# Computing each key feature tile at full width and storing it for both halves of the array

### What does this kernel compute?

```python
def _softmax_kernel(x, R):
    n = jnp.sqrt(jnp.sum(x * x, axis=-1, keepdims=True))
    x = x / jnp.maximum(n, 1e-06)
    p = jnp.einsum('...d,ed->...e', x, R)              # R: (32, 64)
    feats = jnp.concatenate([jnp.sin(p), jnp.cos(p)], axis=-1)
    return feats / math.sqrt(F)
...
q = q * cos + _rotate_half(q) * sin                     # 16 heads
k = k * cos + _rotate_half(k) * sin                     # 8 heads
k = jnp.repeat(k, rep, axis=1)
v = jnp.repeat(v, rep, axis=1)
qp = _softmax_kernel(q, rand_matrix)
kp = _softmax_kernel(k, rand_matrix)
kv = jnp.einsum('bhsf,bhsd->bsfd', kp, v)               # per token
out = jnp.einsum('bhsf,bsfd->bhsd', qp, kv)
```

### What does the change do?

Before, a k tile is one unit like a q tile: two matmuls, each with 64 columns of the feature weights, put the features of head 2n in rows 0 to 63 and those of head 2n+1 in rows 64 to 127 of a PSUM tile. After, a k tile is two units, one for each head: one matmul with all 128 columns of the feature weights (which repeat every 64) puts the features of the one head in both halves of the rows. There are 64 k units and 64 q units, 128 in all; the scratch tensor in DRAM has 8 k tiles and 8 q tiles for each block where it had 4 and 8. The k units of block 0 run two a slot in slots 6 to 9, and from slot 10 on every slot has one unit, the slots of v too. In the attention stage a tile of keys is loaded by one DMA over 128 partitions where two DMAs of 64 partitions read the same rows. The rest of the edits is the count of semaphores and buffers that follows.

```diff
@@ -241,7 +241,9 @@
     SWEEP = blocks * SLOTS
     ALL = 2 * SWEEP
     A_TILES = blocks * K_TILES
+    A_UNITS = 2 * A_TILES
     QK = A_TILES + blocks * Q_TILES
+    UNITS = A_UNITS + blocks * Q_TILES
     BATCH = 4
     BATCHES = QK // BATCH
     UNIT_LAG, SCALE_LAG = 2, 5
@@ -250,7 +252,7 @@
     MM_BANKS, STAGES, STACKS, SPREADS, RAWS = 3, 10, 3, 4, 4
     PIECES = 6 * KT
     STRIP = P // BATCH
-    assert K_TILES == TILES == BATCH and Q_TILES == SLOTS and ALL % MM_BANKS == 2
+    assert K_TILES == TILES == BATCH and Q_TILES == SLOTS and UNITS == 2 * A_UNITS and ALL % MM_BANKS == 2
 
     tiles = tokens // P
     SUB = GROUP // 2
@@ -422,7 +424,6 @@
         route_rank, route_list = route_ps[:, 32:32 + SURE_TILES], route_ps[:, 64:64 + sure // P]
         v_rows = v_scratch.rearrange("(b n t) (g d) -> b (t g) n d", n=GROUPS, t=GROUP, d=HEAD)
         feats = feat_scratch.rearrange("b u p n -> b p u n")
-        k_feats = feat_scratch.rearrange("b u (c d) n -> b d (u c) n", d=HEAD)
         x_rows = x.rearrange("(h n g) d -> n h g d", h=HEADS, g=GROUP // 2)
         out_rows = out.rearrange("(h n g) d -> n h g d", h=HEADS, g=GROUP // 2)
 
@@ -461,18 +462,19 @@
         def column_of(n):
             return Q_TILES + n % K_TILES if n < A_TILES else (n - A_TILES) % Q_TILES
 
-        def feature_of(n):
-
-            return feat_scratch[place_of(block_of(n)), n % K_TILES if n < A_TILES else K_TILES + (n - A_TILES) % Q_TILES]
-
-        def stage_of(e):
-
-            return (e + STAGES - SLOTS) % STAGES
+        def tile_of_unit(e):
+            return e // 2 if e < A_UNITS else A_TILES + e - A_UNITS
+
+        def units_through(n):
+
+            return 2 * (n + 1) if n < A_TILES else A_UNITS + n - A_TILES + 1
 
         def units_at(g):
 
-            n = tile_of(g - UNIT_LAG)
-            return () if n is None else (n,)
+            if 0 <= g - K_TILES - UNIT_LAG < K_TILES:
+                n = g - K_TILES - UNIT_LAG
+                return (2 * n, 2 * n + 1)
+            return (g - UNIT_LAG,) if SLOTS + UNIT_LAG <= g < ALL + UNIT_LAG else ()
 
         def front_at(g):
 
@@ -568,24 +570,26 @@
                     sp.dma_start(norm_scratch[q, 2 * j:2 * j + 2, :], inverse[j * STRIP:j * STRIP + 2, :]).then_inc(norm_stored, 16)
 
             def spread_norms(e):
-                sp.wait_ge(norm_stored, 16 * BATCH * (e // BATCH + 1))
+                n = tile_of_unit(e)
+                sp.wait_ge(norm_stored, 16 * BATCH * (n // BATCH + 1))
                 if e >= SPREADS:
                     sp.wait_ge(frac_done, e - SPREADS + 1)
                 for half in range(2):
-                    row = 2 * (e % BATCH) + half
-                    src = norm_scratch[e // BATCH, row:row + 1, :].to_broadcast([HEAD, TOK_BLOCK])
+                    row = 2 * (n % BATCH) + (e % 2 if e < A_UNITS else half)
+                    src = norm_scratch[n // BATCH, row:row + 1, :].to_broadcast([HEAD, TOK_BLOCK])
                     sp.dma_start(spread[e % SPREADS][half * HEAD:(half + 1) * HEAD, :], src).then_inc(spread_in[e % SPREADS], 16)
 
             def store_feature(e):
                 sp.wait_ge(sin_done, e + 1)
-                sp.dma_start(feature_of(e), stage[stage_of(e)][:]).then_inc(feat_stored[stage_of(e)], 16)
+                dst = feat_scratch[place_of(e // SLOTS), e // A_UNITS * KV_HEADS + e % SLOTS]
+                sp.dma_start(dst, stage[e % STAGES][:]).then_inc(feat_stored[e % STAGES], 16)
 
             def stored(e):
-                sp.wait_ge(feat_stored[stage_of(e)], 16 * (e // STAGES + 1))
+                sp.wait_ge(feat_stored[e % STAGES], 16 * (e // STAGES + 1))
 
             def load_block(bk, parts):
                 b, pairs, groups = bk % 2, Q_TILES // TILES, GROUPS // TILES
-                for e in range(A_TILES + bk * SLOTS, A_TILES + (bk + 1) * SLOTS):
+                for e in range(A_UNITS + bk * SLOTS, A_UNITS + (bk + 1) * SLOTS):
                     stored(e)
                 if bk == 0:
                     sp.wait_ge(mm_done, ALL - SLOTS)
@@ -597,27 +601,24 @@
                     sp.wait_ge(ctx_done, TILES * (bk - 1))
                 for part in parts:
                     u, n = slice(part * pairs, (part + 1) * pairs), slice(part * groups, (part + 1) * groups)
-                    src = feats[blocks - 1 - bk, :, K_TILES + part * pairs:K_TILES + (part + 1) * pairs, :]
+                    src = feats[blocks - 1 - bk, :, KV_HEADS + part * pairs:KV_HEADS + (part + 1) * pairs, :]
                     sp.dma_start(qf[b][:, u, :], src).then_inc(block_in[b], 16)
                     sp.dma_start(vg[b][:, n, :], v_rows[blocks - 1 - bk, :, n, :]).then_inc(block_in[b], 16)
 
             def load_k(t):
                 if t == 0:
                     sp.wait_ge(turned, blocks * TILES)
-                    for e in range(A_TILES - STAGES, A_TILES):
+                    for e in range(A_UNITS - STAGES, A_UNITS):
                         stored(e)
                 if t >= 2:
                     sp.wait_ge(k_laid, t - 1)
                 first = t % TILES * P
-
-                for half in range(2):
-                    src = k_feats[tile_at(t) // TILES, :, 0:KV_HEADS, first:first + P]
-                    sp.dma_start(kraw[t % 2][half * HEAD:(half + 1) * HEAD, :, :], src).then_inc(k_in[t % 2], 16)
+                sp.dma_start(kraw[t % 2][:], feats[tile_at(t) // TILES, :, 0:KV_HEADS, first:first + P]).then_inc(k_in[t % 2], 16)
 
             def load_x(t):
                 if t < 2:
                     for b in (2 * t, 2 * t + 1):
-                        stored(QK - 1 - (stage_of(QK - 1) - b) % STAGES)
+                        stored(UNITS - 1 - (UNITS - 1 - b) % STAGES)
                 elif t < XR:
                     sp.wait_ge(roped, QK)
                 else:
@@ -698,7 +699,7 @@
                 if t == 2 * TILES:
                     sp.wait_ge(roped, QK)
                     sp.wait_ge(norm_done, BATCHES)
-                    sp.wait_ge(frac_done, QK)
+                    sp.wait_ge(frac_done, UNITS)
                     sure_route.load(sp, order_masks, token_ids, count_up, SURE_AT)
                 if 1 <= t <= XR:
                     load_x(t - 1)
@@ -727,7 +728,7 @@
             def scale(e):
                 pool.wait_ge(drained, e + 1)
                 pool.wait_ge(spread_in[e % SPREADS], 32 * (e // SPREADS + 1))
-                nc.gpsimd.tensor_tensor(stage[stage_of(e)][:], stage[stage_of(e)][:], spread[e % SPREADS][:], ALU.mult).then_inc(scaled, 1)
+                nc.gpsimd.tensor_tensor(stage[e % STAGES][:], stage[e % STAGES][:], spread[e % SPREADS][:], ALU.mult).then_inc(scaled, 1)
 
             def scale_of(t):
                 pool.wait_ge(measured1, 3 * t + 3)
@@ -818,7 +819,7 @@
                 dve.wait_ge(cs_in[cs_b], 32 * cs_count(bb))
                 dve.wait_ge(squared, n + 1)
                 if n >= STACKS:
-                    dve.wait_ge(p_done, n - STACKS + 1)
+                    dve.wait_ge(p_done, units_through(n - STACKS))
                 for j in range(2):
                     rows = slice(j * HEAD, (j + 1) * HEAD)
                     for c in range(2):
@@ -835,7 +836,7 @@
                 nc.vector.tensor_scalar(inv, inv, 1e6, 0.15915494309189535, ALU.min, ALU.mult).then_inc(bounded, 1)
 
             def fraction(e):
-                t, w = stage[stage_of(e)], spread[e % SPREADS]
+                t, w = stage[e % STAGES], spread[e % SPREADS]
                 dve.wait_ge(scaled, e + 1)
                 nc.vector.tensor_scalar(w[:], t[:], phases[:, 0:1], ROUND, ALU.add, ALU.add).then_inc(whole_done, 1)
                 dve.wait_ge(whole_done, e + 1)
@@ -845,7 +846,7 @@
             def late_slots():
 
                 rope(ALL - 1, QK - 1)
-                dve.wait_ge(p_done, QK - 1)
+                dve.wait_ge(p_done, units_through(QK - 2))
                 for c in range(SUBS):
                     context_low(0, c)
                 for i in pieces_at(ALL):
@@ -1026,12 +1027,12 @@
             def drain(e):
                 act.wait_ge(p_done, e + 1)
                 if e >= STAGES:
-                    act.wait_ge(feat_stored[stage_of(e)], 16 * (e // STAGES))
-                nc.scalar.activation(stage[stage_of(e)][:], pair_ps[e % 2][:], ACT.Copy).then_inc(drained, 1)
+                    act.wait_ge(feat_stored[e % STAGES], 16 * (e // STAGES))
+                nc.scalar.activation(stage[e % STAGES][:], pair_ps[e % 2][:], ACT.Copy).then_inc(drained, 1)
 
             def sine(e):
                 act.wait_ge(frac_done, e + 1)
-                nc.scalar.activation(stage[stage_of(e)][:], stage[stage_of(e)][:], ACT.Sin, bias=phases[:, 1:2],
+                nc.scalar.activation(stage[e % STAGES][:], stage[e % STAGES][:], ACT.Sin, bias=phases[:, 1:2],
                                      scale=-TURN).then_inc(sin_done, 1)
 
             def slot(g):
@@ -1062,7 +1063,7 @@
```

(20 more changed lines are left out.)

### Where does the old version spend its time?

The page is one execution under the profiler, slowest core; times in us unless marked ns, Lnnn a source line. Parts: engine busy times, 40 slices in busy tenths (PEclk is TensorE's granted clock), DMA queues, the critical chain, the costliest instruction groups (busy, mean ns, idle before and its releaser), DMA issues.

```text
span 2866.2 us, 41091 instructions
## 1 busy us (share of the span) xinstructions
PE 2762.7 (96%) x15924; PEld 2160.4 (75%) x15924; DVE 1651.9 (58%) x2443; ACT 807.1 (28%) x1050; POOL 409.9 (14%) x463
## 2 busy tenths in 40 slices
PE   7999999999999799999599999999999999999997
PEld 6777776666666688887478878888887888888885
DVE  7776766776778566679444444444463444444444
ACT  3322223343345223332322212122142122112112
POOL 1111110112111333433400010000021000000003
PEclk9999999999999899999799999999999999999998
DMA  6564522445465887784421121111144111111112
GB/s 226 174 214 157 178 88 97 150 154 178 148 181 164 195 189 174 168 179 112 160 68 52 52 61 65 44 51 51 44 125 140 44 51 51 44 51 51 44 44 59
DMA packets 216211, 320.90 MB, mean 112 GB/s; under 512 B 50624, under 2 KB 116800, under 8 KB 216064
## 3 DMA queue, kind: packets, MB, share of 16 engines
q1 hardware_dynamic: 202928, 281.64, 33.7%
q0 software_dynamic: 7952, 27.81, 3.3%
q10 hardware_dynamic: 5184, 9.44, 1.0%
HBM read 234.51 MB, written 84.31 MB: 111 GB/s over the span
## 4 chain that ended last, share of the span: by engine, by line
PE 24%; issue 23%; DMA 1%; POOL 1%; ACT 1%; DVE 0%; SPq 0%; ACTq 0%; POOLq 0%; DVEq 0%
PE f_h_ps L1847 12%; PE f_o_ps L1869 12%; DMA f_raw<-in_w 1%; DMA out_x<-f_acc,chosen 0%; POOL out_x L1495 0%; PE f_h_ps L1808 0%; ACT f_w_hi L1703 0%; DVE f_w_lo L1574 0%; POOL out_x L1541 0%; POOL f_var_eps L1473 0%; POOL f_rows L1482 0%; POOL f_rstd L1477 0%; ACT f_act_out L1712 0%; ACT f_acc L1685 0%; PE f_o_ps L203 0%
## 5 line engine op out<-in xcount | busy, mean ns | idle before, releaser
L1586 DVE TENSOR_TENSOR f_acc<-f_o_ps,f_acc 128x512 f32<-128x512 f32 x512 | 345.8, 689 | 230.0 <-PE f_o_ps L1869 229.3
L1869 PE MATMUL f_o_ps<-f_w_hi,f_h_hi 128*128 128x512 f32 x1024 | 401.0, 392 | 12.7 <-DVE f_acc L1586 10.9
L1847 PE MATMUL f_h_ps<-f_xt_hi,f_w_hi 128*128 128x512 f32 x1024 | 401.4, 392 | 3.6 <-DVE f_xt_lo L1597 3.6
L1869 PE MATMUL f_o_ps<-f_w_lo,f_h_hi 128*128 128x512 f32 x1024 | 400.1, 391 | 0.0
L1869 PE MATMUL f_o_ps<-f_w_hi,f_h_lo 128*128 128x512 f32 x1024 | 400.0, 391 | 0.0
L1847 PE MATMUL f_h_ps<-f_xt_hi,f_w_lo 128*128 128x512 f32 x1024 | 399.0, 390 | 0.0
L1847 PE MATMUL f_h_ps<-f_xt_lo,f_w_hi 128*128 128x512 f32 x1024 | 399.0, 390 | 0.0
L1703 ACT ACTIVATE f_w_hi<-f_raw 128x1024 fp32r<-128x1024 f32 x128 | 135.2, 1056 | 878.4 <-DMA f_raw<-in_w 878.4
L825 DVE SCALAR_TENSOR_TENSOR p_stacked<-p_mm,p_bias,p_cs 64x512 f32<-64x512 f32 x384 | 287.8, 749 | 137.5 <-ACT p_squares L1020 70.1
L1574 DVE TENSOR_TENSOR f_w_lo<-f_raw,f_w_hi 128x1024 fp32r<-128x1024 f32 x128 | 156.3, 1221 | 333.9 <-ACT f_w_hi L1703 333.9
L1869 PEld LDWEIGHTS f_o_ps<-f_w_hi,f_h_hi 128*128 128x128 f32 x1024 | 193.2, 189 | 54.9 <-DVE f_acc L1586 12.2
(11 more groups left out here) (242 smaller groups left out, 4349.3 us busy)
## 6 DMA issues: line engine op xcount, KB each, us to landing
f_raw<-in_w SPq DMA_DIRECT2D x128, 512.0 KB
p_spread<-norm_scratch SPq DMA_DIRECT2D x192, 128.0 KB, 3.8
feat_scratch<-p_stage SPq DMA_DIRECT2D x96, 256.0 KB, 3.6
p_xt<-in_x SPq DMA_DIRECT2D x32, 512.0 KB, 4.1
m_kraw<-feat_scratch SPq DMA_DIRECT2D x64, 256.0 KB, 7.6
m_qf<-feat_scratch SPq DMA_DIRECT2D x32, 512.0 KB, 5.6
m_xr<-in_x SPq DMA_DIRECT2D x32, 512.0 KB, 8.0
out_x<-m_xr SPq DMA_DIRECT2D x32, 512.0 KB, 4.5
```

The source lines that it names most:

```text
L1586: nc.vector.tensor_tensor(acc[at], o_ps[j % O_BANKS][:], acc[at], ALU.add).then_inc(added, 1)
L1847: last = nc.tensor.matmul(h_ps[b][f][:], a, w, start=(k == 0 and t == 0), stop=(k == KT - 1 and t == 2))
L1869: last = nc.tensor.matmul(o_ps[j % O_BANKS][:], a, b, start=(f == 0 and t == 0), stop=(f == FT - 1 and t == 2))
```

### How long did it take before?

| what | value |
|---|---|
| time, median of 3 runs | 2870.07 us (2868.01 to 2873.22) |
| profiled execution: its own time / its span | 2868.01 us / 2866.2 us |
| mean granted TensorE clock | 0.985 |
| TensorE busy | 2762.7 us (96%) |
| VectorE busy | 1651.9 us (58%) |
| ScalarE busy | 807.1 us (28%) |
| GpSimd busy | 409.9 us (14%) |
| units in the projection slots | 96 (32 of k, 64 of q) |
| bytes moved by DMA | 320.90 MB, mean 112 GB/s |

### Faster or slower?

New time over old: 1.0064, so slower.

The changed kernel takes 2887.43 us (median of 4 runs, 2885.58 to 2892.88) against 2869.06 us of the kernel before (2868.01 to 2873.22): ratio 1.0064, 95% interval 1.0052 to 1.0077. It is 18 us slower, half of the 36 us that were forecast. The profiled executions have spans of 2882.9 and 2866.2 us, both at a mean granted clock of 0.985.

A forecast was written before the change was run, and what follows sets the result against it. The prediction took TensorE to bound the first 64 slots: 32 added k units at 1.10 us give +35 us, with 0 to 5 us of new waits and nothing back from key loads. It forecast 2906 us, range 2897 to 2918, slower at 0.95.

The forecast's parts named there:

- What bounds: First 64 slots: TensorE, busy 313.79 of 315 us, pays added work in full; other engines' additions cost nothing if they fit.
- The price of a unit: TensorE, first 64 slots: each full-width k unit costs what a pair costs, 1.10 us; 32 more units add 35 us.
- The sum: Whole kernel: 32 x 1.10 = +35 us on TensorE, 0 to 5 us of new waits, nothing back for key loads.
- New waits: Block 0 with its double k units: some 0 to 5 us of new waits may come.
- fits: VectorE, first 64 slots: about 42 us more over some 390 us, reaching its last-64-slot share, 255.90 of 350 us.
- Key loads: Attention stage: same bytes in half the DMAs, loaded two tiles ahead, so nothing given back.
- The other side: Full-width units cost 0.55 us, TensorE's sum stays, simpler key loads shorten the attention start: 2865 us; no separate chance given.

### Why was the prediction wrong in size?

**The main cause of the 18 us** is TensorE's work on the key features (a unit is the matmuls that make one tile of them): 32 pairs of 64-column matmuls at 1.20 us each became 64 full-width matmuls at 0.86 us each, 55.0 us in place of 38.4, so 16.6 us more on an engine that before was busy for 313.79 of 315 us there. With two full-width matmuls for each k tile put into the kernel before, and no other part of the change, it took 2888.81 us, ratio 1.0055; the whole change has 1.0064.

**What bounds: right in the main.** The forecast was that TensorE's added time in the first 64 slots is paid in full and the other engines' is not as long as it fits. With every second k unit cut to 32 of its 512 tokens, which puts TensorE's units at 35.2 us, below the 38.4 of before, and with all other additions kept, the ratio fell from 1.0064 to 1.0017. That it did not fall to 1 shows that the rest was hidden behind TensorE and not free.

**The price of a unit: the step that failed.** The forecast put the full-width matmul at the price of the pair, and that price at 1.10 us, for 32 x 1.10 = 35 us more. The pair's price was read up to the first product matmul behind it; the product matmul behind that one starts 0.34 us after it in place of 0.23, so the pair costs 1.20 us. And the full-width matmul does not cost the same: it costs 0.86 us. The forecast reasoned that a half of the columns is streamed for the same 512 columns of data as the whole, so both forms take the same. That holds inside a run of narrow matmuls: with each k unit made as a pair of 64-column matmuls, two pairs one behind the other cost 2.06 us, so the second adds 0.86 us, as a full-width matmul does. A pair that stands alone among 128-column matmuls has 0.34 us on top. That this is the price of changing to narrow columns and back, and not of the second matmul's instructions, is shown by one 64-column matmul alone, with no partner: it cost 1.19 us, and a kernel with such k units took 2900.13 us, ratio 1.0092. The Trainium skill, "TensorEngine Tiling (Array Packing)", section "Key Properties", says that a change of tiling mode drains TensorE; by that rule the unit that leaves the 128-column mode and comes back pays and the one that stays does not. The traces agree, with 1.19 us for the unit that leaves and 0.86 us for the one that stays.

**The sum after mending.** Units 16.6 us, longer waits for VectorE's rows 3.3 us, a wait for weights between the halves that is 0.6 us longer, and some 1.5 us from matmuls 0.43 us apart just behind it make 22 us; the first output matmul of the attention stage starts 21.0 us later. The span grew by 16.7 us only, as the rest of it took 1946.5 us where it had taken 1950.8. Of these 4.3 us, 0.8 lie ahead of the first feed-forward product and 3.5 behind it, where no keys are loaded. In one profiled execution each, the rest took 1946.5, 1947.1, 1947.8 and 1951.7 us in the kernels with one load for each key tile, and 1950.8, 1951.4, 1951.9 and 1952.7 us in those with two. The groups nearly part, so that the key loads have a share in it is not excluded, but most of the difference lies where they do not act, and its cause stays open.

**New waits: about right in size, wrong in where.** The forecast allowed 0 to 5 us in block 0. It was 3.3 us, of which one wait of 2.08 us stands right behind the slots of block 0 that have two k units each, and the rest is spread over five later blocks at 0.57 us each, in place of 0.2 to 0.3. The forecast let VectorE fit because its 256 us would be what it has in the last 64 slots, with TensorE never idle. But those slots last 350 us and the stretch of the first ones 315: the share rose to 0.81, above the 0.73 of the last 64 slots, so that comparison was no ground for "fits". The waits depend on how slow TensorE itself is: TensorE waits 15.4 us for the normalised rows in the changed kernel, 11.7 us with each k unit made as a pair, 21.2 us with every second k unit cut to 32 tokens. For the same reason dearer units did not cost their full price: with k units as pairs of 64 columns they cost 22 us more than in the changed kernel by the sum, and the first output matmul came 14.6 us later than there, the whole ratio being 1.0096.

**Key loads: right as far as the times can tell.** The forecast gave nothing back for one DMA of 128 partitions in place of two of 64. With the two loads put back the ratio was 1.0059 (1.0042 to 1.0076) against 1.0064; a gain of a few microseconds would not be seen in that.

**The other side.** The strongest rival was that full-width units cost half of a pair, 0.55 us, for no loss at all. The measured price of 0.86 us lies between that and the 1.10 us of the sum, and the forecast range of 2897 to 2918 us had no room for anything between.

### What carries over to other kernels?

Price a small matmul of another shape by the distance from the last regular matmul ahead of it to the second regular one behind it, not to the first, and don't carry the price over to a form with another column width without a row that shows it: a narrow unit alone among full-width matmuls cost 0.34 us more than a full-width one here, and a second narrow one right behind it cost no more than a full-width one. Where one engine is nearly always busy, its added time is the loss to first order. But it may also wait now and then for a second engine that is nearly as busy, and when the first gets slower these waits shrink, so gains and losses come out smaller than the sum: 22 us of dearer units gave 14.6 us. Compare the load of two stretches by shares, not by microseconds, when they differ in length. A small wait of TensorE may cost more than itself: the granted clock fell behind one of 2.69 us here.

### What did the runs show of the hardware?

- An f32 matmul over 512 columns of data costs TensorE 0.86 us with 128 columns of weights among 128-column matmuls, 1.19 us with 64, and two of 64 in the two halves cost 1.20 us together: the second half is free. Two such pairs in a row cost 2.06 us, so the change of width costs 0.34 us, once for a run of narrow matmuls.
- The weight load of a 64-column matmul behind a 128-column one started 0.55 us behind the load ahead of it, at the start of its own matmul; that of a full-width one started 0.23 us behind it, under the running matmul.
- Right behind four matmuls of 32 columns, going to 128 columns in place of 64 saved 0.14 us only (2.06 against 2.20 us for the group).
- Behind the wait between the two halves of the slots the matmuls of the changed kernel were 0.43 us apart in place of 0.23 for about eight starts (granted clock 0.83 over those 10 us). The length of this wait alone does not tell when this happens: it happened after waits of 2.69, 2.08, 4.17 and 4.46 us in four kernels, and not after 2.09 and 3.26 us in two others. What decides it stays open.
